# Attention on one Trainium2 core: next batch's key loads moved to the head of a batch, query loads kept between the first and second rows of maxima

## The chip, the cores and the metric

The kernel runs on one core of one Trainium2 chip. The metric is the device time of one execution in microseconds; three executions of the kernel before took 1155.29, 1158.86 and 1160.38 us, so the median is 1158.86 us.

## The reference

The program is two transformer layers on x of shape 8 x 512 x 128 in float32. Layer 0 is attention with 16 heads of 8 dimensions plus a mixture of eight experts; layer 1 is attention over the heads of each token plus a quantised MLP. The change touches the attention of layer 0 only:

```python
q = (x @ Wq.T + bq).reshape(b, n, H, HD)
k = (x @ Wk.T + bk).reshape(b, n, H, HD)
v = (x @ Wv.T + bv).reshape(b, n, H, HD)
score = jnp.einsum('bihd,bjhd->bhij', q, k)
attn = jax.nn.softmax(score / SQRT_D, axis=-1)
o = jnp.einsum('bhij,bjhd->bihd', attn, v).reshape(b, n, f)
return o @ Wo.T + bo
```

Here b = 8 batches, n = 512 tokens, H = 16 heads, HD = 8.

## The kernel before, in words

The program has four stages in a row: `prep` (norms, projections, routing), `attention`, `experts` and `layer1`. `prep` splits queries and keys into three bfloat16 parts each and writes them to `qscr` and `kscr` in DRAM. `attention` works batch by batch. For each batch it needs the queries in `QZ` and the keys in `KS`, both with two halves p (one for the present batch, one for the next). `load_qk` (L165) loads one batch into a half: with n = 0 it issues twelve DMAs of 64 KB for the queries (L174), with n = 1 six DMAs of 64 to 192 KB for the keys (L179). Each counts up the semaphore `s_qk` of its half.

A batch has 16 steps, u = 0 to 15; g = u // 4 is the group of heads. In each step TensorE issues four score products (L836, of the step after) and four maximum products (L816), alternating, and before the last pair the four value products of this step (L848). The maximum products belong to work two groups ahead: at u = 8 they cross into the next batch, and there TensorE waits until all 18 loads of that batch have landed (L809). VectorE reduces each maximum product to a column of maxima (L739), ScalarE takes the exponential of each score product (L681). The maximum products share three PSUM banks by `max_bank` (L569), and at tile 64 (u = 8) the product waits for all reductions before it (L814), since its bank is that of tile 63.

The maxima of a group are transposed by TensorE (L823), negated by ScalarE (L687), split into three bfloat16 rows by GpSimd (L156 to L638) and loaded by SP from `mrow` into three rows of `QZ` (`load_max`, L593, three DMAs, L597). The score products of group g wait for these rows at its first step (L828); they are issued one step ahead, at u = 3, 7, 11 and 15.

SP is the queue that issues all of these DMAs in the order of its program. In a batch b (L609) it issues, for g = 0 to 3: the rows of maxima of the following group (waiting for GpSimd); after the rows of g = 0 the queries of batch b + 1, and after the rows of g = 1 the keys of batch b + 1. Ahead of the queries it waits until the scores of all batches before b are done (L616), since they read the half that is overwritten. The first and last batches are written out by hand, the others run in a loop over pairs (`pipelined`, L33). GpSimd also issues three indirect DMAs per group, the scatter of routed rows (L651), on a queue of its own.

Of the kernel before, what the change touches and what calls it, by code (L numbers as in the profile page):

```python
# [9 lines left out]
B, T, F, H, D = 8, 512, 128, 16, 8  # L10
# [22 lines left out]
def pipelined(eng, n, unroll, head, tail, step):  # L33

    def out(s):
        step(s, s % unroll, lambda o=0: (s + o) // unroll, s)

    for s in range(head):  # L40
        out(s)
    rounds = (n - head - tail) // unroll
    assert rounds * unroll == n - head - tail
    if rounds:
        with eng.Fori(0, rounds) as r:
            for k in range(unroll):
                at = head + k
                step(r * unroll + at, at % unroll, lambda o=0, at=at: r + (at + o) // unroll, None)
    for s in range(n - tail, n):
        out(s)  # L50
# [19 lines left out]
def build(nc, a, out):  # L70
# [33 lines left out]
    with ctx:  # L104
        def sb(name, shape, dt=FP32, stack=ctx):
            return stack.enter_context(nc.sbuf_tensor(name, shape, dt))
# [58 lines left out]
        def load_qk(eng, QZ, KS, s_qk, b, p, which):  # L165

            for n in which:
                src = (qscr, kscr)[n][bass.ds(b, 1)].rearrange("b h r x t -> h (b r) (x t)")
                for hp in range(2):
                    row = hp * KROWS  # L170
                    for k in range(3):
                        if n == 0:
                            for _ in range(3 - k):
                                eng.dma_start(QZ[row:row + D, p, :, hp, :], src[hp, k * D:(k + 1) * D].rearrange("r (x t) -> r x t", t=T)  # L174
                                              ).then_inc(s_qk[p], 16)
                                row += D
                        else:
                            rows = (3 - k) * D
                            eng.dma_start(KS[row:row + rows, p, :, :], src[hp, 0:rows].rearrange("r (x t) -> r x t", t=T)).then_inc(s_qk[p], 16)  # L179
                            row += rows  # L180
# [326 lines left out]
        def attention(v_all, xf_tok, QZ, KS, VA, s_qk, scale):  # L507
# [8 lines left out]
            with stage() as (st, sem):  # L516
# [19 lines left out]
                def s(name):  # L536
                    return sem(f"{name}_a")
# [6 lines left out]
                s_sc, s_pr, s_av = s("scores_ready"), s("probs_ready"), s("values_applied")  # L544
# [42 lines left out]
                with nc.Block() as block:  # L587
                    @block.sync
                    def _(sp):
                        sp.dma_start(wo[:, :], a["WoT"]).then_inc(s_w, 16)  # L590
                        sp.dma_start(bo[:, :], a["bo"].to_broadcast([P, F])).then_inc(s_w, 16)

                        def load_max(x, xp, g, p):  # L593
                            sp.wait_ge(s_m4, x + 1)
                            for m in range(MROWS):
                                row = 2 * KROWS + m
                                sp.dma_start(QZ[row:row + 1, p, 2 * g:2 * g + 2, :, :].rearrange("p a h (b t) -> p (a h b) t", t=P),  # L597
                                             mrow[:, xp, m, :]).then_inc(s_mrow[xp], 16)

                        load_max(0, 0, 0, 0)  # L600
                        sp.wait_ge(s_wfr, 1)
                        flat = w[:, :, :].rearrange("p a b -> p (a b)")
                        for m, name in enumerate(("w_gate", "w_up")):
                            for k, (r0, rows) in enumerate(IT):
                                col = (3 * m + k) * F
                                sp.dma_start(flat[0:rows, col:col + F], a[name][r0:r0 + rows, :]).then_inc(s_mw, 16)
                        sp.dma_start(flat[:, 6 * F:6 * F + I], a["w_down"]).then_inc(s_mw, 16)

                        def step(b, p, turn, edge):  # L609
                            for g in range(G):  # L610
                                if edge == B - 1 and g == G - 1:
                                    break
                                load_max(b * 4 + (g + 1), (g + 1) % 2, (g + 1) % 4, p if g < 3 else 1 - p)
                                if g < 2 and edge != B - 1:
                                    if g == 0 and edge != 0:
                                        sp.wait_ge(s_sc, b * 64)  # L616
                                    load_qk(sp, QZ, KS, s_qk, b + 1, 1 - p, (g,))
                        pipelined(sp, B, 2, 1, 1, step)

                    @block.gpsimd  # L620
# [1074 lines left out]
        with ExitStack() as v_stack:  # L1695
            s_qk = [v_stack.enter_context(nc.semaphore(f"qk_loaded{p}")) for p in range(2)]
# [3 lines left out]
            QZ = sb("QZ", [P, 2, 8, 2, T], BF16, v_stack)  # L1700
            KS = sb("KS", [P, 2, 8, T], BF16, v_stack)
# [56 lines left out]
```

## Time and profile before

| | us |
|---|---|
| median of three executions | 1158.86 |
| the profiled execution | 1160.93 |
| span of its trace | 1159.2 |
| TensorE busy in the span | 957.0 |
| attention, first to last product of TensorE | about 121 to 560 |

One execution was profiled; times in the rows are us from the start of the span. In a timeline a line gives start, duration, engine, line of the code, operation, out<-in, how many instructions are merged, and in brackets the idle time of the engine in front and what ended it. The ends of matmuls are modelled: in a dense sequence the next product starts before the end that is listed for the one before.

### The profile page before, as it was taken

Reading aid. Unit: us, or ns where it says so; the run is one execution under the profiler, and the core shown is the slowest. Engines: PE = TensorE matmul, PEld = TensorE weight load, DVE = VectorE, ACT = ScalarE, POOL = GpSimd, SP = SyncE. Lnnn points to the kernel's source line nnn. Section 1 sums busy time; section 2 is a strip of 40 time slices with the busy share of each in tenths; the row PEclk is TensorE's granted clock in tenths of the full one; section 3 lists DMA queues with packets and bytes.
Section 4 is the critical chain, followed back from the end, with each engine's and each line's share of the span. In section 5 each row is a group of like instructions: output and inputs, shape, how many; then the busy total and the mean of one; then the engine's idle time right before and its main releaser. Section 6 shows DMA issues by size and latency. Waiting matters only on the chain. (4 is left out here: it accounts for less than half of the span.)

```text
span 1159.2 us, 17326 instructions
## 1 busy us (share of the span) xinstructions
PE 957.0 (83%) x4773; PEld 538.5 (46%) x4773; DVE 860.3 (74%) x1402; ACT 705.0 (61%) x1277; POOL 661.7 (57%) x616
## 2 busy tenths in 40 slices
PE   0663799998999999999499899989248999999994
PEld 0442123333333333332277677767125767767773
DVE  5457778786888788787277777777148999999992
ACT  2455166675777677677477677766126677677752
POOL 6643143433344331113257777777448999999894
PEclk9877599999999999999799999999659999999996
DMA  9263030302122130300243444342051111010000
GB/s 303 54 138 82 25 70 16 75 27 62 34 51 57 35 64 1 55 2 2 89 131 109 132 138 138 111 122 67 27 66 19 23 28 24 10 19 10 10 6 14
DMA packets 78177, 70.84 MB, mean 61 GB/s; under 512 B 14329, under 2 KB 68860, under 8 KB 77244
## 3 DMA queue, kind: packets, MB, share of 16 engines
q1 hardware_dynamic: 62652, 54.97, 18.5%
q0 software_dynamic: 13440, 14.56, 5.7%
q10 hardware_dynamic: 2016, 0.50, 0.2%
q8 instruction: 30, 0.49, 0.2%
q14 instruction: 39, 0.32, 0.1%
HBM read 50.86 MB, written 24.96 MB: 65 GB/s over the span
## 5 line engine op out<-in xcount | busy, mean ns | idle before, releaser
L739 DVE TENSOR_REDUCE mx_a<-ps 128x1 f32<-128x512 f32 x512 | 324.1, 683 | 88.1 <-PE ps L816 87.6
L681 ACT ACTIVATE PR_a<-ps 128x512 f32<-128x512 f32 x512 | 272.4, 601 | 116.5 <-PE ps L836 109.8
L816 PE MATMUL ps<-KS,QZ 96*128 96x512 bf16 x512 | 205.3, 403 | 25.4 <-DMA KS<-kscr 12.8
L836 PE MATMUL ps<-QZ,KS 99*128 99x512 bf16 x512 | 196.7, 389 | 9.9 <-ACT PR_a L681 8.5
L156 POOL TENSOR_TENSOR mrow_a<-nm_a,unit_col 16x128 bf16<-16x128 f32 x32 | 12.4, 389 | 264.8 <-ACT nm_a L687 264.8
L1326 POOL TENSOR_TENSOR pv<-ex,qkv 128x2048 f32<-128x2048 f32 x32 | 150.6, 4707 | 11.6 <-ACT ex L1565 11.6
L848 PE MATMUL ps<-PR_a,VA 128*32 128x512 f32 x1024 | 140.4, 621 | 0.7 <-ACT PR_a L681 0.7
L816 PEld LDWEIGHTS ps<-KS,QZ 96*128 96x128 bf16 x512 | 50.6, 99 | 190.0 <-DVE mx_a L739 128.4
L979 POOL TENSOR_TENSOR w_lo_e<-raw_e,w_hi_e 128x512 fp32r<-128x512 f32 x69 | 89.2, 1307 | 62.4 <-ACT w_hi_e L1007 62.1
L1647 PE MATMUL ps<-prod,ident 128*128 128x256 f32 x512 | 114.2, 381 | 8.1 <-issue 7.6
L985 POOL DMA_INDIRECT ytok<-yt_e,dest_e x92 | 94.1, 1023 | 31.5 <-issue 23.5
L1647 PEld LDWEIGHTS ps<-prod,ident 128*128 128x128 f32 x512 | 96.0, 190 | 24.2 <-issue 11.6
L1123 PE MATMUL ps<-x_hi_e,w_hi_e 128*128 128x512 f32 x184 | 79.5, 432 | 18.8 <-DVE h_e L1073 18.8
L1445 DVE TENSOR_REDUCE o<-pv 128x128 f32<-128x2048 f32 x32 | 72.3, 2258 | 12.6 <-POOL pv L1326 12.6
L836 PEld LDWEIGHTS ps<-QZ,KS 99*128 99x128 bf16 x512 | 50.4, 99 | 64.2 <-ACT PR_a L681 24.1
L1073 DVE SCALAR_TENSOR_TENSOR h_e<-ps,bias_e,act_a_e 128x512 f32<-128x512 f32 x92 | 68.6, 745 | 14.5 <-ACT act_a_e L1025 14.0
L1046 ACT CAST h_hi_e<-h_e 128x512 fp32r<-128x512 f32 x92 | 57.0, 620 | 36.5 <-DVE h_e L1073 36.5
L1110 DVE TENSOR_TENSOR h_lo_e<-h_e,h_hi_e 128x512 fp32r<-128x512 f32 x92 | 73.6, 800 | 0.1
L1125 PE MATMUL ps<-x_hi_e,w_lo_e 128*128 128x512 f32 x184 | 73.1, 397 | 0.0
L1124 PE MATMUL ps<-x_lo_e,w_hi_e 128*128 128x512 f32 x184 | 72.9, 396 | 0.0
L651 POOL DMA_INDIRECT xs<-xf_tok,place x64 | 62.7, 979 | 16.4 <-issue 16.4
L161 DVE TENSOR_TENSOR prod<-ps,qkv 128x1792 f32<-128x1792 f32 x32 | 63.1, 2013 | 5.3 <-ACT qkv L1544 5.3
(236 smaller groups left out, 1779.2 us busy)
## 6 DMA issues: line engine op xcount, KB each, us to landing
QZ<-qscr SPq DMA_DIRECT2D x96, 64.0 KB
xs<-in_blank SPq DMA_DIRECT2D x1, 6072.0 KB, 24.0
xt_e<-xs SPq DMA_DIRECT2D x23, 264.0 KB, 3.8
raw_e<-in_W1a SPq DMA_DIRECT2D x23, 256.0 KB, 2.8
raw_e<-in_W1b SPq DMA_DIRECT2D x23, 256.0 KB, 3.3
raw_e<-in_W SPq DMA_DIRECT2D x23, 256.0 KB, 3.6
x_tok<-ytok POOLq DMA_DIRECT2D x16, 256.0 KB, 5.1
qscr<-part_p SPq DMA_DIRECT2D x16, 192.0 KB, 2.8
```

Source lines behind the costliest of these rows:

```text
L681: nc.scalar.activation(PR[:, u % 2, j, :], ps[:, pos % 3, :], ACT.Exp, scale=scale).then_inc(s_pr, 1)
L739: nc.vector.reduce_max(mx[:, g % 2, col:col + 1], ps[:, max_bank(g, u, i), :], AX.X).then_inc(s_mxr, 1)
L816: nc.tensor.matmul(ps[:, max_bank(g, u, i), :], q[:, qt * P:(qt + 1) * P], kk, start=True, stop=True).then_inc(s_mxp, 1)
L836: nc.tensor.matmul(ps[:, pos % 3, :], k[:, kt * P:(kt + 1) * P], q, start=True, stop=True).then_inc(s_sc, 1)
L848: last = nc.tensor.matmul(ps[32 * j:32 * j + 32, AVB, :], VA[:, p, kt * H + 4 * j + g, at:at + 32], PR[:, u % 2, j, :], start=(g % 2 == 0 ...
L979: nc.gpsimd.tensor_tensor(w_lo[s % NB][:, n, :], raw[s % 2][:, n, :], w_hi[s % NB][:, n, :].bitcast(FP32), ALU.subtract).then_inc(s_wlo, 1)
L985: nc.gpsimd.indirect_dma_start(out=ytok[:, :], out_offset=bass.IndirectOffsetOnAxis(ap=dest[:, s % 4, i:i + 1], axis=0), in_=yt[:, s % 2, ...
L1110: nc.vector.tensor_tensor(h_lo[:, ft, :], h32[:, ft % 2, :], h_hi[:, ft, :].bitcast(FP32), ALU.subtract).then_inc(s_lo, 1)
L1123: nc.tensor.matmul(out, hi, m_hi, start=start, stop=False)
L1125: return nc.tensor.matmul(out, lo, m_hi, start=False, stop=stop)
L1326: nc.gpsimd.tensor_tensor(pv[:, k, :].rearrange("p (h d g) -> p h d g", d=D, g=H), ex[:, j % 2, k, :].rearrange("p (h g) -> p h g", g=H).u ...
L1647: last = nc.tensor.matmul(ps[:, SC, k * HH:(k + 1) * HH], ident[:, :], prod[:, j % 2, k, d * HH:(d + 1) * HH], start=d == 0, stop=d == D - 1)
```

## The change

In SP's program for a batch, the key loads of the next batch are issued first, ahead of the first rows of maxima, and the wait for the scores of the batches before goes with them. The query loads are issued behind the first rows of maxima and ahead of the second, as before. The last batch loads nothing, as before.

```diff
                             for g in range(G):
                                 if edge == B - 1 and g == G - 1:
                                     break
+                                if g == 0 and edge != B - 1:
+                                    if edge != 0:
+                                        sp.wait_ge(s_sc, b * 64)
+                                    load_qk(sp, QZ, KS, s_qk, b + 1, 1 - p, (1,))
                                 load_max(b * 4 + (g + 1), (g + 1) % 2, (g + 1) % 4, p if g < 3 else 1 - p)
-                                if g < 2 and edge != B - 1:
-                                    if g == 0 and edge != 0:
-                                        sp.wait_ge(s_sc, b * 64)
-                                    load_qk(sp, QZ, KS, s_qk, b + 1, 1 - p, (g,))
+                                if g == 0 and edge != B - 1:
+                                    load_qk(sp, QZ, KS, s_qk, b + 1, 1 - p, (0,))
```

## Rows read from the trace of the kernel before

**Rows 1.** The page: TensorE's busy time, and its granted clock in 40 slices.

```profile
PE 957.0 (83%) x4773; PEld 538.5 (46%) x4773; DVE 860.3 (74%) x1402; ACT 705.0 (61%) x1277; POOL 661.7 (57%) x616
...
PEclk9877599999999999999799999999659999999996
```

**Rows 2.** Waits of TensorE, 150 to 540 us: waiter <- cause: total, times, longest.

```profile
PE ps L816 <- DMA KS<-kscr: 12.8, 7, 3.1
PE ps L836 <- ACT PR_a L681: 7.0, 15, 0.6
```

**Rows 3.** Timeline of SP's queue in one batch: start, duration, line, DMAs.

```profile
241.18 1.77 SPq L597 DMA_DIRECT2D QZ<-mrow_a  x3
...
253.91 2.05 SPq L597 DMA_DIRECT2D QZ<-mrow_a  x3
256.24 10.73 SPq L174 DMA_DIRECT2D QZ<-qscr  x12
267.09 1.84 SPq L597 DMA_DIRECT2D QZ<-mrow_a  x3
269.05 2.47 SPq L179 DMA_DIRECT2D KS<-kscr  x6
```

**Rows 4.** Timeline of TensorE in the same batch, around u = 8.

```profile
274.67 0.39 PE L816 MATMUL ps<-KS,QZ 96*128 96x512 bf16 x1
...
278.37 0.39 PE L816 MATMUL ps<-KS,QZ 96*128 96x512 bf16 x1 [3.09 <-DMA KS<-kscr]
...
284.36 1.07 PE L848 MATMUL ps<-PR_a,VA 128*32 128x512 f32 x8
...
287.21 1.06 PE L848 MATMUL ps<-PR_a,VA 128*32 128x512 f32 x8
```

**Rows 5.** Timelines of TensorE and VectorE at u = 8, one batch later.

```profile
329.29 0.39 PE L816 MATMUL ps<-KS,QZ 96*128 96x512 bf16 x1
329.52 0.38 PE L836 MATMUL ps<-QZ,KS 99*128 99x512 bf16 x1
...
329.72 0.69 DVE L739 TENSOR_REDUCE mx_a<-ps 128x1 f32<-128x512 f32 x1
...
330.85 0.39 PE L816 MATMUL ps<-KS,QZ 96*128 96x512 bf16 x1 [0.95 <-DMA KS<-kscr]
...
335.22 1.07 PE L848 MATMUL ps<-PR_a,VA 128*32 128x512 f32 x8
```

**Rows 6.** Timeline of TensorE: the last score product of a batch.

```profile
245.76 0.38 PE L836 MATMUL ps<-QZ,KS 99*128 99x512 bf16 x1
```

**Rows 7.** DMA issues of the page: a 64 KB load, us to landing.

```profile
w_a<-in_w_gate SPq DMA_DIRECT2D x2, 64.0 KB, 2.0
```

**Rows 8.** Timeline of ScalarE and TensorE at the start of u = 15.

```profile
300.79 0.60 ACT L681 ACTIVATE PR_a<-ps 128x512 f32<-128x512 f32 x1 [0.78 <-PE ps L836]
...
301.53 0.38 PE L836 MATMUL ps<-QZ,KS 99*128 99x512 bf16 x1 [0.56 <-ACT PR_a L681]
```

**Rows 9.** Stretches at the seven stalls: PE busy, granted clock, DMA share, GB/s.

```profile
170.00:174.40 4.40, 4.16 (x16) 0.61 0.00 0
225.00:229.40 4.40, 4.40 (x17) 0.61 0.05 14
280.00:283.60 3.60, 3.60 (x13) 0.53 0.01 1
330.00:336.00 6.00, 5.15 (x31) 1.00 0.00 1
382.00:386.40 4.40, 3.93 (x15) 0.61 0.00 0
434.00:440.00 6.00, 4.85 (x31) 1.00 0.00 0
488.00:492.00 4.00, 4.00 (x15) 0.57 0.01 1
```

**Rows 10.** Timeline of TensorE: first score product that wants the first rows (u = 3).

```profile
259.11 0.38 PE L836 MATMUL ps<-QZ,KS 99*128 99x512 bf16 x1
```

## The prediction, made before the changed kernel was run

> **What bounds the kernel now.** I read the page first, then the waits of the attention stage, then the timelines of three engines around the longest wait. The page says that TensorE is the busiest engine and that its granted clock is nine tenths or full over nearly all of the attention slices, which run from about 121 to 560 us [rows 1]. The waits of TensorE in that stage name two causes only: the key rows from DMA, 7 times, 12.8 us in all, and the exponentials of ScalarE, 15 times, 7.0 us [rows 2]. Seven is the number of batches that have a next batch. So the key loads end last at one place of each batch.
>
> The timeline of the SP queue shows why [rows 3]. In the batch that I follow, the three row DMAs of the first maxima begin at 253.91, the twelve query DMAs at 256.24 and take 10.73 us to issue (0.89 us each), the second row DMAs follow at 267.09, and the six key DMAs begin only at 269.05 and are issued by 271.52. TensorE wants all 18 at the first maximum product of tile group 8 (u = 8). It issued the last product of u = 7 at 274.67 and got the next one off at 278.37 [rows 4], 9.3 us after the first key DMA was issued.
>
> Away from that point TensorE sets the pace: from one value product (L848) to the next it takes 2.85 us (284.36 to 287.21 in rows 4), and VectorE needs for its four reductions 4 x 0.69 = 2.76 us [rows 5]. Nothing in the following groups runs faster than 2.85 us to catch up, so what a stall costs is not given back later in the batch.
>
> **The change part by part.** (1) The key loads of the next batch move from behind the second row loads to the head of the batch. What is issued is the same: 6 key and 12 query DMAs. SP is free there: the row DMAs before it begin at 241.18 and take 1.77 us, and the next ones can't begin before 253.91, since they wait for GpSimd's split of the maxima [rows 3]. The wait for the scores of the batch before moves with the loads. The last of those scores is the product at 245.76, which takes 0.38 us [rows 6], so SP sits in this wait from 242.95 to about 246.2. Behind it on SP stands only the row load of 253.91, so the wait delays nobody. The six issues take 2.47 us by rows 3, to about 248.7. If a key load takes in its new place what it takes now (9.3 us from first issue to release), it has landed at about 255.5, some 20 us before it is wanted. Cost of the new place: nothing, as long as the row loads behind it are not held up; that is priced under the rivals.
>
> (2) The query loads stay between the first and the second row loads, and are now the last to land. The last of them is issued by 256.24 + 10.73 = 266.97. How long this one takes to land the trace does not show. The nearest row is a 64 KB load on the same queue, 2.0 us [rows 7]; the far bound is what the key loads need now from the end of their issue to the release, 278.37 - 271.52 = 6.85 us, for 768 KB issued in 2.47 us. So the queries are there at about 269, at the latest at 273.8. I take 269. The product wants them at 274.67 + 0.44 = 275.1 (two products of 0.22 us stand between). Both ends are early, so the DMA wait at u = 8 goes away in all seven batches.
>
> (3) What is late next. The first product of u = 8 writes the same PSUM bank as the last product of u = 7 (tiles 63 and 64 both fall on bank 0 by the formula of `max_bank`), and waits for its reduction. That hold is hidden under the DMA wait today. In the batch with the shortest DMA wait the last product of u = 7 starts at 329.29, its reduction runs from 329.72 for 0.69 us, to 330.41 [rows 5]; the DMA let go at 330.85. With a semaphore latency the product can start at about 329.29 + 1.2 = 330.5. The same kind of hold, with an exponential for a reduction, is visible at u = 15: the exponential starts at 300.79, takes 0.60 us, and the score product starts at 301.53, after a wait of 0.56 us [rows 8]; that is 0.14 us after the end. So for each batch the time that is won is the present start of the product less (start of the product before + 1.2). Since the listed wait begins after the score product between them (0.22 + 0.39 us after the start in question), this is the listed wait less 0.59 us. Sum: 12.8 - 7 x 0.59 = 8.7 us. Bounds of the hold: were it nothing, the sum would be 12.8 + 7 x 0.17 = 14.0 us (the modelled end of a product lies some 0.17 us behind the earliest start of the next [rows 5]); were it as long as the shortest waits now, 0.95 us, it would be 12.8 - 6.7 = 6.1 us.
>
> (4) The clock. After five of the seven stalls the granted clock falls to half for some microseconds: it is 0.53 to 0.61 on average in the stretches behind the stalls near 170, 225, 280, 382 and 488, and 1.00 behind the two shortest, at 330 and 435 [rows 9]. What one such fall costs is read from TensorE's own rows: from the first product of u = 8 to the value product of u = 9 it takes 284.36 - 278.37 = 5.99 us with the fall [rows 4] and 335.22 - 330.85 = 4.37 us without [rows 5], so 1.62 us; five times 8.1 us. The holds that stay are shorter than the two stalls (0.95 us at 330.85) that no fall followed, so I expect the five falls to go.
>
> The sum is 8.7 + 8.1 = 16.8 us. All of it lies on TensorE's path, which is continuous from the stall to the end of the stage; the experts start only when that stage has ended. The profiled execution took 1160.93 us (span 1159.2), so this one becomes 1144.1; it lies 2.1 us above the median of 1158.86, so the forecast is 1142.1, that is 0.9855 of before.
>
> Weighed against the Trainium skill: the trace shows falls only behind DMA waits of TensorE, and full clock through the waits of 0.56 us at u = 15 [rows 8, 9]. The page "TensorE: Matmul & The Clock Gate", section "A second HAM failure mode: psum-queue depth-cycling", says that a kernel can also lose its clock again and again through very short idle times between groups of matmuls as they go round the PSUM banks. By that rule the short bank holds at u = 8 and u = 15 would do it too, the falls would stay, and the sum would be 8.7 us and not 16.8. It is the first rival.
>
> **The rivals.** (A) The falls of the clock are not the work of the DMA wait and stay. For it: they stand behind the stalls, where TensorE already works again [rows 9]. Against it: no fall stands anywhere else in the steady part, where the 0.56 us holds are as frequent. Time: 1158.9 - 8.7 = 1150.2. The case includes one in which about half of them stay, 1146.
>
> (B) The DMA wait stays, since it is the queries that come late. It needs more than 8.1 us from the last query issue to the release (275.1 - 266.97), and the far bound is 6.85. Then the wait would shrink by at most the 2 or 3 us between the issues of keys and queries; the short stalls vanish, the clock mostly recovers. If instead the bytes alone, not their order, set the end, nothing changes: 1157 to 1159. Against: the six key issues alone stand 4.6 us behind the last query issue.
>
> (C) Slower. The key loads now stand ahead of the row loads of the first maxima (253.91) in SP's queue, and the scores of tile group 4 (u = 4), issued in u = 3, wait for those rows. Place: the score product at 259.11 [rows 10]. The row issues end at 253.91 + 2.05 = 255.96, so there are 3.1 us for landing, of which 2.0 us are the landing itself by rows 7. If the keys land at 255.5 the row loads find the engines nearly free and the loss is nothing. It starts when the key loads end more than a microsecond after the rows are issued, and it eats the whole gain when the rows are late by 16.8 / 7 = 2.4 us in every batch, that is when the keys need some 13 us instead of 9.3. With waits as long as the longest of today (3.1 us) and a fall of the clock after each, it would be 7 x (3.1 + 1.62) = 33 us lost against 16.8 won: 1175. For it: the same loads in one queue, and the window between them is only 7.7 us (246.2 to 253.91). Against it: the key loads need 9.3 us in a stretch where the scatters of GpSimd and the rows share the engines, and the queue is empty when they start in the new place.
>
> The Trainium skill, page "DMA: Bandwidth & Descriptors", section "Queues, rings and completion order", says that each DMA engine takes the descriptors of one ring in the order of the ring. By this rule rows can't overtake keys, which is what (C) needs; the trace can't show it, since no row load stands right behind a key load now.
>
> (D) The change does not do what it says: the keys of the first batch, which need no wait, are issued right behind the weight loads at about 141 us. If they collided with the first row loads, it would be one stall in one batch, 3 us at most. It lies inside the range.
>
> **How the numbers follow.** Forecast (all seven waits down to the hold, at least four falls gone) 0.72, 1137 to 1147. Rival A in full or half 0.13, 1146 to 1151. A row wait of up to 2 us per batch (C, mild) 0.05, 1146 to 1156. Rival B 0.06, 1153 to 1159. Rival C in full 0.04, 1160 to 1175. The low end of the range is a sum without the hold, 14.0 + 8.1 = 22 us, so 1136.5; the high end takes in A and half of the mild C: 1152. About 0.5% of the time (5.8 us) is what a measurement of this kernel can tell from no change: faster than 1153.1 are the forecast, A and nearly all of mild C, 0.89; within 0.5% is B and the rest of mild C, 0.07; slower 0.04.
>
> **What would show it.** In the profile after: SP issues six key DMAs about 0.5 us after the last score of a batch and about 7.7 us before the first rows; TensorE's waits list no DMA of the keys at L816, and the first product of u = 8 starts 1.2 us after the one before; the granted clock stays 1.00 from about 150 us to the last batch; the steps of 2.85 us are the same elsewhere; the stage ends 17 us earlier, and the experts and layer 1 take as long as before. Wrong would be: a wait for the query DMAs at L816 (B), a wait for `mrow` DMAs at the score products of u = 3 (C), or half clock at u = 9 without a long wait in front (A). The falls of the clock in the later stages come at the idle times between stages; that they shift with the earlier start may move the sum by a microsecond or two either way.

## The result and the profile after

The changed kernel took 1144.82 us (median of four executions, 1141.81 to 1146.62), the kernel before 1157.07 us with its new executions counted in; the ratio is 0.9891, interval 0.9852 to 0.9930. Timed again in six executions it took 1142.59 us against 1158.16, ratio 0.9872 (0.9843 to 0.9901). The forecast was 1142.1 us, ratio 0.9855, inside both intervals, though at the edge of the first; by the medians the first comparison says 12.3 us won and the second, which has more executions, 15.6. The kernel before has medians between 1153.7 and 1158.2 us in the comparisons of this document, so each ratio is taken against its executions beside the changed one. The profiled execution after took 1146.62 us (span 1144.8).

Waits of TensorE in the steady part of attention of the changed kernel, 150 to 520 us (everything lies some 18 us earlier by then, so this ends at the same work of the last batch as the 540 us of [rows 2]; waiter <- cause: total, times, longest; the stage's lines are two higher than before, L816 is L818, L836 is L838, L848 is L850):

```profile
PE ps L838 <- ACT PR_a L683: 6.6, 14, 0.6
PE ps L818 <- DVE mx_a L741: 4.1, 7, 0.7
```

The DMA wait of [rows 2] is gone in all seven batches, and in its place stand seven waits for VectorE, 4.1 us. The SP queue in batch 2, answering to [rows 3]:

```profile
239.04 2.39 SPq L179 DMA_DIRECT2D KS<-kscr  x6
246.62 2.83 SPq L597 DMA_DIRECT2D QZ<-mrow_a  x3
249.56 10.23 SPq L174 DMA_DIRECT2D QZ<-qscr  x12
259.90 26.92 SPq L597 DMA_DIRECT2D QZ<-mrow_a  x9
```

The keys go out 7.6 us before the first rows (forecast 7.7). The DMA share of the engines in that stretch (stretch, length, granted clock, DMA share, GB/s) says when the keys had moved:

```profile
240.00:242.00 2.00, 1.00 0.86 176
242.00:244.00 2.00, 1.00 0.75 143
244.00:246.00 2.00, 1.00 0.30 53
246.00:248.00 2.00, 1.00 0.05 10
```

By 246 us, some 7 us after the first issue, the traffic is nearly over, and the first rows are issued at 246.62 into a queue that is almost empty. The scores of u = 3 wait for no rows: the steps into u = 3 and u = 4, value product to value product, take 43.27 us over seven batches, as in the trace of before. TensorE at u = 8 of the same batch, answering to [rows 4, 5], and the same clock stretch as in [rows 9], here for the whole steady part:

```profile
267.38 0.39 PE L818 MATMUL ps<-KS,QZ 96*128 96x512 bf16 x1
267.61 0.38 PE L838 MATMUL ps<-QZ,KS 99*128 99x512 bf16 x1
268.56 0.39 PE L818 MATMUL ps<-KS,QZ 96*128 96x512 bf16 x1 [0.57 <-DVE mx_a L741]
```

```profile
150.00:540.00 390.00, 375.22 (x2153) 1.00 0.18 39
```

The first product of u = 8 starts 1.18 us after the one before (forecast 1.2), and the clock is full from 150 to 540 us; in the trace of before it is 0.98 on average from 150 to 560.

### The profile page after: what moved, and what is told of

Its sections match the earlier page's. It is cut to its first block and busy times, and to the rows that moved or that the text cites. A ratio compares the mean times of both kernels' runs of the same rounds, so it can differ in the third digit from the quotient of the medians.

```text
span 1144.8 us, 17326 instructions
## 1 busy us (share of the span) xinstructions
PE 956.5 (84%) x4773; PEld 542.9 (47%) x4773; DVE 862.1 (75%) x1402; ACT 705.1 (62%) x1277; POOL 661.5 (58%) x616
## 5 line engine op out<-in xcount | busy, mean ns | idle before, releaser
L818 PE MATMUL ps<-KS,QZ 96*128 96x512 bf16 x512 | 202.5, 398 | 16.6 <-DMA bo_a<-in_bo 12.5
L838 PE MATMUL ps<-QZ,KS 99*128 99x512 bf16 x512 | 193.8, 384 | 10.0 <-ACT PR_a L683 8.6
L850 PE MATMUL ps<-PR_a,VA 128*32 128x512 f32 x1024 | 136.4, 605 | 0.7 <-ACT PR_a L683 0.7
L818 PEld LDWEIGHTS ps<-KS,QZ 96*128 96x128 bf16 x512 | 50.1, 98 | 176.0 <-DVE mx_a L741 131.2
L1075 DVE SCALAR_TENSOR_TENSOR h_e<-ps,bias_e,act_a_e 128x512 f32<-128x512 f32 x92 | 68.6, 745 | 15.2 <-ACT act_a_e L1027 14.7
L838 PEld LDWEIGHTS ps<-QZ,KS 99*128 99x128 bf16 x512 | 49.8, 98 | 62.8 <-ACT PR_a L683 23.3
```

The costliest lines, as they stand in the source:

```text
L818: nc.tensor.matmul(ps[:, max_bank(g, u, i), :], q[:, qt * P:(qt + 1) * P], kk, start=True, stop=True).then_inc(s_mxp, 1)
L838: nc.tensor.matmul(ps[:, pos % 3, :], k[:, kt * P:(kt + 1) * P], q, start=True, stop=True).then_inc(s_sc, 1)
L850: last = nc.tensor.matmul(ps[32 * j:32 * j + 32, AVB, :], VA[:, p, kt * H + 4 * j + g, at:at + 32], PR[:, u % 2, j, :], start=(g % 2 == 0 ...
```

## The experiments

**The changed kernel again.**

> The changed kernel once more, timed in five rounds against the kernel before, and a second trace of it. The prediction's sum said 16.8 us won, the first comparison showed about 12 us. If the sum is right for a typical execution, the ratio is 0.9855 and the gain 16 to 17 us. If part of the gain is given back behind the attention stage (the first trace shows the stage 16.2 us shorter and the whole span 14.4 us), the ratio stays at 0.989 and this trace again shows experts or layer 1 longer than before by 2 us. If that was chance, this trace shows the experts as long as before, and the ratio differs because the kernel before has fewer falls of the clock in a typical execution than in the profiled one.

Ratio 0.9872 (0.9843 to 0.9901). VectorE's last step of each expert slot dates the experts stage (first and last start); the kernel before, the first and the second trace of the changed one:

```profile
L1097 DVE TENSOR_TENSOR yt_e<-ps,wgt_e x23: 690/692/692, 597.0 to 821.8; 128x512 f32<-128x512 f32 x23
```

```profile
L1099 DVE TENSOR_TENSOR yt_e<-ps,wgt_e x23: 691/692/693, 581.0 to 808.0; 128x512 f32<-128x512 f32 x23
```

```profile
L1099 DVE TENSOR_TENSOR yt_e<-ps,wgt_e x23: 691/692/692, 578.1 to 802.2; 128x512 f32<-128x512 f32 x23
```

224.8, 227.0 and 224.1 us. The 2.2 us that the experts took longer in the first trace are not there in the second; in the twelve traces of all kernels of this case this stretch goes from 223.3 to 227.0 us, so they don't come with the change each time.

**The kernel before, two more traces.** No edit.

> The kernel before once more, for a second trace. The first trace shows seven DMA waits at u = 8 of 0.95 to 3.09 us, and half clock behind five of them. If the price of the falls in the sum (five, 8.1 us) is typical, this trace shows four to six again. If which waits are followed by a fall is chance, the number differs by two or more, and the gain of the change differs between executions by 1.6 us for each.

> A third trace of the kernel before, for the same count: seven DMA waits, their lengths, and how many have half clock behind them. With five as the typical count, four to six; with chance, anything from two to seven. The sum of the seven listed waits should be 11 to 14 us in each.

They took 1153.64 and 1151.06 us. What the three traces of the kernel before say of u = 8, with the time lost there against the changed kernel (the two steps into u = 8 and u = 9, value product to value product, summed over seven batches, less the same steps of the changed kernel):

| trace of before | listed DMA waits | falls of the clock behind them | lost at u = 8 and 9 |
|---|---|---|---|
| first (1160.93 us) | 12.8 us, 7 | 5 | 16.9 us |
| second (1153.64 us) | 10.7 us, 6 | 2, one of them twice as long | 11.8 us |
| third (1151.06 us) | 14.3 us, 7 | 4 | 16.7 us |

So the sum of 16.8 us was exact for the execution from which it was made, and the three traces have 15.1 us on average. The number of falls alone doesn't set the loss: the third trace has one fall fewer than the first and nearly the same loss, since its waits are longer. The two falls of the second trace, the first of them 6.8 us long where the others are 3.4 (stretch, length, PE busy, granted clock, DMA share, GB/s):

```profile
170.00:177.00 7.00, 6.75 (x21) 0.54 0.04 11
328.00:334.00 6.00, 5.34 (x21) 0.72 0.00 1
```

The second trace has a batch in which the keys came in time (the wait is then VectorE's, 0.64 us), and this stretch behind the longest wait of that trace, 2.92 us, with no fall at all:

```profile
276.00:282.00 6.00, 5.12 (x31) 1.00 0.00 1
```

**A wait put back without a DMA.** The edit is to the changed kernel.

```diff
+                extra = t("extra", [P, 2, 8])
...
+                                    if u == 7 and edge != B - 1 and i == 2:
+                                        for n in range(2):
+                                            nc.vector.reduce_max(extra[:, p, n:n + 1], v_all[:, span(b, TT), :].rearrange("p i f -> p (i f)"), AX.X)
```

> The changed kernel with two more reductions of 128 x 512 (over values in SBUF, their results unused) on VectorE in u = 7, ahead of the reduction for which the first product of u = 8 waits. It puts back a wait of about the old length at u = 8 without any DMA. Each takes about 0.6 us, so the listed wait grows from 0.57 to about 1.8 us in seven batches: 8.4 us more. If a long wait of TensorE is what takes its clock away, whatever it waits for, falls to half clock stand behind some of the seven waits again, 1.6 us each: 1153 to 1163, and half clock in the trace right behind u = 8. If falls belong to the DMA waits only, full clock everywhere in the stage and 1151 to 1153.

1154.92 us, ratio to before 1.0004 (0.9980 to 1.0028): this wait for VectorE alone eats what the change won. The listed waits are 1.39 us once and 1.73 to 1.74 us six times. The stretches behind the waits of equal length, in order of time:

```profile
220.00:225.00 5.00, 4.93 (x19) 0.66 0.01 2
273.00:278.50 5.50, 5.20 (x20) 0.69 0.01 1
326.00:332.00 6.00, 5.46 (x32) 1.00 0.00 1
378.00:384.00 6.00, 5.85 (x34) 1.00 0.04 12
429.00:435.00 6.00, 5.21 (x31) 1.00 0.00 1
481.00:487.00 6.00, 5.60 (x22) 0.72 0.00 1
```

Three of six have a fall; where the step into u = 9 lies whole in it, this step takes 4.46 and 4.48 us instead of 2.85, which is the price of 1.62 us again. So a fall needs no DMA, only a wait of TensorE; and waits of the same 1.73 us have one or have none. Rival A (the falls stay when the DMA waits go) is out: they went with the waits, and came back with a wait of another cause.

**The hold under the DMA wait: turned banks.** The last tile of a batch moves to another of the three banks, in the kernel before and in the changed one; the order inside a batch alternates.

```diff
+                def turned(k, p):
+                    if k == 63:
+                        return 1 + p
+                    return (0, 2, 1)[k % 3] if p else k % 3
...
-                    return SM + (16 * ((g + 2) % 4) + 4 * u + i) % 3
+                    return SM + turned(16 * ((g + 2) % 4) + 4 * u + i, p ^ ((g + 2) // 4))
...
-                    pe.wait_ge(s_mxr, b * 64 + k - {0: 0, 1: 3, 2: 3}.get(k % 64, 2))
+                    pe.wait_ge(s_mxr, b * 64 + k - {63: 1, 0: 3}.get(k % 64, 2))
...
-                    pe.wait_ge(s_pr, (b - 1) * 64 + {0: 64, 1: 62, 2: 63}[pos])
+                    pe.wait_ge(s_pr, (b - 1) * 64 + {0: 61, 1: 63, 2: 64}[pos])
```

(and the wait of score tile 63 one tile later, the banks of scores by `turned` in the same way)

> The kernel before with the turned banks. The prediction took 0.59 us off each DMA wait, since a bank hold is hidden under it. If this is so, turning the banks wins nothing at u = 8 here: the DMA waits keep their length (0.9 to 3.1 us) and only the hold at u = 15 goes, 7 x 0.7 = 5 us: 1153. If the hold and the DMA wait add up, both places win and the time is 1148. Moving the keys on top of the turned banks would then be worth 1153 - 1136.7 = 16 us or more, against 14 to 15 with the banks as they were: the hold that the prediction deducted comes back as a gain.

> The changed kernel with the PSUM banks of the last tile of a batch turned, for maximum and score products alike, so that the first product of the next batch no longer falls on the bank of the one just before it. The two holds that the trace of the changed kernel shows are 0.57 us of listed wait, 0.7 us of time, at u = 8 behind VectorE and at u = 15 behind ScalarE, in seven batches each. If TensorE is otherwise the bound, 14 x 0.7 = 9.9 us are won against the changed kernel: about 1135, ratio to before 0.981. If VectorE or ScalarE are already as late there (2.76 us of reductions in a step of 2.85 us, and one more operation in u = 7), the waits only move to the following products and 0 to 4 us are won: 1141 to 1145.

In the kernel before: 1149.34 us, ratio 0.9967 (0.9940 to 0.9993), about 4 us won where 5 were expected (10 if the hold and the DMA wait added up), and the DMA waits are still there:

```profile
PE ps L821 <- DMA KS<-kscr: 11.0, 7, 2.9
```

In its trace the seven steps into u = 15 took 5.1 us less. So under the DMA wait the hold cost nothing, as the deduction of 0.59 us per batch had it. In the changed kernel: 1136.67 us, ratio 0.9809 (0.9780 to 0.9838), against 1142.59 of the changed kernel timed beside it. TensorE's waits from 150 to 520 us are down to one line:

```profile
PE ps L843 <- ACT PR_a L688: 3.6, 10, 0.5
```

The step into u = 8 went from 3.70 to 3.14 us, that into u = 15 from 3.56 to 2.85, so 7 x 1.27 = 8.9 us in the trace and 5.9 in the medians (9.9 were expected), and the kernel with both edits beats the two kernels of this case. With turned banks the move of the keys is worth 0.9809 / 0.9967 = 0.984, about 18 us, from two comparisons, so 0.4% (5 us) either way: that it is worth more than the 15 us without them is what the deduction says, but these times don't show it. The traces do: with turned banks the steps into u = 8 and u = 9 lose 17.0 us to listed waits of only 11.0 us and three falls, one of them twice as long.

**All 18 loads at the head of the batch.**

```diff
-                                    load_qk(sp, QZ, KS, s_qk, b + 1, 1 - p, (1,))
+                                    load_qk(sp, QZ, KS, s_qk, b + 1, 1 - p, (1, 0))
                                 load_max(b * 4 + (g + 1), (g + 1) % 2, (g + 1) % 4, p if g < 3 else 1 - p)
-                                if g == 0 and edge != B - 1:
-                                    load_qk(sp, QZ, KS, s_qk, b + 1, 1 - p, (0,))
```

> All 18 loads of the next batch, keys and then queries, are issued ahead of the first rows of maxima. This is rival C with its condition met. The issues take 2.5 + 10.7 us from about 246.2 (relative to the batch of the prediction), so the rows go out at 259.4 instead of 253.9 and land at about 262.4 to 263, and the score product of u = 3 that wants them at 259.1 waits 3 to 4 us in each of seven batches. If rows queued behind loads cost what the prediction says, that is 7 x 3.5 = 25 us, and with a fall of the clock of 1.6 us after each 36 us: 1170 to 1181 against 1145 of the changed kernel, slower than before. If the rows had slack that the prediction did not see, the time is that of the changed kernel. No wait for keys or queries at u = 8 in either case.

1204.77 us, ratio 1.0397 (1.0359 to 1.0435), far more than expected. SP's queue (two of its six key DMAs have no record), TensorE and the DMA share (columns as above) in batch 4:

```profile
375.81 1.55 SPq L179 DMA_DIRECT2D KS<-kscr  x4
377.45 9.96 SPq L174 DMA_DIRECT2D QZ<-qscr  x12
387.56 1.84 SPq L597 DMA_DIRECT2D QZ<-mrow_a  x3
```

```profile
395.68 0.61 PE L836 MATMUL ps<-QZ,KS 99*128 99x512 bf16 x1 [7.77 <-DMA QZ<-mrow_a]
```

```profile
388.00:390.00 2.00, 1.00 0.59 74
390.00:392.00 2.00, 0.64 0.56 87
392.00:394.00 2.00, 0.50 0.43 82
394.00:396.00 2.00, 0.50 0.00 0
```

The seven waits are 3.7 to 7.9 us, 41.4 in all, and half clock follows each. The rows, 12 KB, are issued by 389.4 and let go of TensorE at 395.7, 6.3 us later (1.5 to 7.6 us in the seven batches): the engines go on moving data until about 394. So the rows waited for what stood ahead of them in the queue, and not only for their issue. The mechanism of rival C is shown; the expectation, 1170 to 1181, was too low since it went by times of issue.

**Queries first, keys second.** The two groups of the change swapped: `(0,)` at the head, `(1,)` behind the first rows.

> The two load groups of the change swapped: queries at the head of the batch, keys between the first and the second rows. If only the time at which the last load lands counts for u = 8, the wait for DMA at u = 8 is gone here too (keys issued about 259 to 261.5, landed by 268 to 270.5, wanted at 275). But twelve query DMAs of 0.89 us each last from 246.2 to 256.9, past 253.9, when the first rows are ready, so these go out 3 us later, land at about 260.5, and u = 3 waits 1 to 1.9 us for them. Price 7 to 13 us, and if falls of the clock follow any long wait of TensorE, some of them come back at u = 3: 1152 to 1164. If the order of the two groups does not matter, 1145 like the changed kernel.

1173.68 us, ratio 1.0164 (1.0119 to 1.0208), where 1152 to 1164 were expected. No wait for keys or queries at u = 8; the rows of u = 3 are waited for in all seven batches, 1.5 to 4.4 us and not 1 to 1.9, 18 us in all. It matters which group stands at the head: the keys are issued in 2.4 us and are out of the way in 7, the queries need 10.3 us for their issues, more than the head has room for. Behind the third wait of this kernel, 1.52 us, and the fifth, 1.90 us:

```profile
262.00:268.00 6.00, 5.03 (x30) 1.00 0.72 131
...
368.00:374.00 6.00, 5.31 (x21) 0.72 0.47 87
```

The wait of 3.04 us at 210.8 had no fall either.

**Queries late.** The query loads one place on, behind the second rows: `if g == 1` in place of `if g == 0` around `load_qk(..., (0,))`.

> The changed kernel with its query loads moved on by one place, behind the second rows of maxima, where the key loads were before. It asks how much slack the queries have, and whether it was the place or the keys that made the wait. The second rows go out at about 1.4 us earlier than now (nothing is ahead of them), the queries then need 10 us to issue and 2 us to land, about 12.5 us after the rows are ready at 258.4 in the trace of the changed kernel (batch 2), so at about 272.5; TensorE wants them at 268. Wait of 4 to 4.5 us at u = 8, of which 0.6 is the hold that is there anyway, and a fall of the clock after most: 7 x 3.7 = 26 us and 5 to 11 us, so 1170 to 1182. If the keys as such were the cause (their 8 KB rows, their bytes), this kernel has no long wait and stays at 1143.

1199.59 us, ratio 1.0368 (1.0323 to 1.0414), where 1170 to 1182 were expected. SP and TensorE in batch 2:

```profile
279.51 10.80 SPq L174 DMA_DIRECT2D QZ<-qscr  x12
```

```profile
293.70 0.61 PE L818 MATMUL ps<-KS,QZ 96*128 96x512 bf16 x1 [6.38 <-DMA QZ<-qscr]
```

The same place that cost the keys 1 to 3 us costs the queries 5.1 to 8.2, so it is the place that makes the wait, whichever group stands there, and the queries are the worse one. It also gives a number that the prediction did not have: from the end of the query issues (290.3) to the release are 3.4 us (3.2 to 5.5 in the seven batches). In the changed kernel the issues of this batch end at 259.8, so by an estimate from this number the queries have landed at about 263.2, and they are wanted at 267.8: 4.6 us of slack, and 4 to 6 in the seven batches.

**Keys and queries in the middle.** Both groups, keys first, between the first and the second rows; the edit is to the kernel before.

```diff
                                 load_max(b * 4 + (g + 1), (g + 1) % 2, (g + 1) % 4, p if g < 3 else 1 - p)
-                                if g < 2 and edge != B - 1:
-                                    if g == 0 and edge != 0:
+                                if g == 0 and edge != B - 1:
+                                    if edge != 0:
                                         sp.wait_ge(s_sc, b * 64)
-                                    load_qk(sp, QZ, KS, s_qk, b + 1, 1 - p, (g,))
+                                    load_qk(sp, QZ, KS, s_qk, b + 1, 1 - p, (1, 0))
```

> Keys and then queries, all 18 loads, between the first and the second rows of maxima: the place of the queries, without the use of the free head of the batch. By times of issue alone all is well: the queries are issued by about 262, the second rows right behind, landing at 264, wanted in u = 7 at about 265; no waits, 1143 to 1150. But the run with all loads at the head showed rows landing up to 6 us after their issue behind the queries: queries that queue behind keys are not moved at their rate of issue but in one piece of 11 to 12 us after the keys. By this the keys end at about 257, the queries at 269, the second rows behind them at 270, and u = 7 waits about 5 us in each of seven batches, with falls of the clock: 1180 to 1195.

1175.53 us, ratio 1.0176 (1.0131 to 1.0221). The rows that are wanted in u = 7 are waited for in six of the seven batches, 0.8 to 3.3 us, 12.2 us in all, less than the 5 us each that were expected, and 1175.5 lies below the 1180 to 1195 of the expectation; the 18 loads keep the engines busy for some 15.5 us, not for 20. From the DMA share in batch 2, where the keys are issued from 259.3 and the last query by 272.3:

```profile
260.00:262.00 2.00, 1.00 0.97 170
...
272.00:274.00 2.00, 1.00 0.49 150
274.00:276.00 2.00, 1.00 0.14 39
```

The direction of the second theory holds (queries behind keys delay the rows), its size does not. And the free head of the batch is needed: the order keys, queries, rows is not enough without it.

## Why the prediction was right, and where it was off

**What bounds, and that the DMA wait goes.** Right in all seven batches: no wait for keys or queries is left at u = 8 (rival B), and none for rows at u = 3, in the first batch neither, where the keys stand right behind the weight loads (rival D). The case for it stood on two things, that SP is idle at the head of a batch and that the queries have slack. The first was exact to 0.1 us. The second was right with less to spare: the prediction took 2.0 us for a landing from a load of another kind, and the queries need 3.2 to 5.5 us; the far bound of 6.85 covered it. The sum did not change, since the slack in this batch went from 6 to 4.6 us and not below nothing.

**What is late next.** Right: the bank hold took the place of the DMA wait, 0.57 us listed (0.66 in the first batch), 1.18 us from product to product. Without this deduction the sum would have been 21 us. The trace of before showed this hold nowhere at u = 8, the code did (one bank for tiles 63 and 64), and its twin at u = 15 gave the size.

**The clock.** The price of a fall, 1.62 us, and that the falls go with the waits, were right. The mis-sized term is their number. Five times 1.62 = 8.1 us was read from one execution and taken for what a typical execution has; three traces have 5, 2 and 4. Between the traces of before the time lost at u = 8 and 9 differs by 5 us, and its mean is 15.1 us. The traces of the whole stage agree: from the first to the last value product it takes 411.8, 406.1 and 411.6 us before and 394.2 and 396.0 after, 14.7 us less on average. Three and two traces are few, so how much of the step from 16.8 to the 12.3 and 15.6 us of the medians is due to this is not shown. The prediction saw that the two shortest waits had no fall and took the length for the reason. That is half of it: of the 20 DMA waits in the three traces none of the six under 1.2 us had a fall and 11 of the 14 from 1.5 us up did, but of six waits of 1.73 us three had one, and waits of 3.04 and 2.92 us had none. What else decides in which wait the clock falls was not settled; no run here varied it alone. By the Trainium skill, page "TensorE: Matmul & The Clock Gate", section "HAM oscillation — how this bites in real kernels", a kernel loses its clock again and again in the DMA waits between its groups of matmuls. The traces agree that waits for DMA do it, and hold2, the run with the two added reductions, adds that a wait for VectorE does it as well. What the Trainium skill's section on depth-cycling says of short gaps, which was rival A's, is not borne out here: of the holds of about 0.6 us 20 for ScalarE and 7 for VectorE stand between 150 and 540 us, and the clock stays full for these 390 us.

**Behind the stage.** The first trace of after shows less than the stage won: the last products of attention start at 544.41 against 562.19, 17.8 us earlier, and the span is 14.4 us shorter. In between lie half clock over the last products (0.51 from 545 to 548), and the experts' 2.2 us, absent in the second trace. From the last value product to the end it is 601.9, 599.8 and 599.2 us before, 605.4 and 599.7 after, and 606.7 in the changed kernel with turned banks, so the 8.9 us of that trace don't all reach its end. The prediction allowed a microsecond or two for this; whether the change costs something here on average stays open.

**Slower (rival C).** Its mechanism exists and its point of decision was placed right in kind: with the rows behind the queries in the queue the kernel is 1.6 to 4% slower (queries first, keys and queries in the middle, all at the head). In the change it has no weight, since the keys are through before the rows are issued. Its price was too low: it took 3.1 us for the longest wait, and rows that stand behind other loads were waited for up to 7.9 us.

## What to carry to other kernels

Where one queue feeds several consumers, look for the stretch in which it is idle, and put there the transfer that is issued and moved quickest; a slow one put in the same place holds up the small urgent transfers behind it. Before the gain of a removed wait is claimed in full, look in the code for the wait that it covered (here a buffer shared by the last and the first tile), price it from a twin that is visible, and take it away as the next step: it was worth 6 us more. What one trace shows of the clock holds for that execution: count the falls in several traces before they enter a sum.

## What the runs showed of the hardware

Small row loads of 12 KB that stood behind 1.5 MB of keys and queries on SP's queue were there 1.5 to 7.6 us after their issue had ended (all 18 loads at the head), and the last of twelve query loads of 64 KB 3.2 to 5.5 us after (queries late). A wait of TensorE of 1.73 us for VectorE was followed by half clock in three of six cases, and the DMA waits of 1.5 to 3.4 us of the kernel before in 11 of 14; a fall of 3.4 us cost 1.6 us.
